# Cross-attention and feed-forward of a decoder layer joined in one block, tokens stationary in the up products

### What does this kernel compute?

```python
def cross(target, source, mask, Wq, bq, Wk, bk, Wv, bv):  # target (4, 256, 512): tokens are channels
    q = einsum('oc,bct->bot', Wq, target) + bq            # 16 heads of 16 channels
    k, v = ...                                            # the same from the source
    dot = mask * (q_h.T @ k_h) / 4 - (1 - mask) * 1e6     # (512, 512) for each head
    return (softmax(dot) * mask) @ v                      # back to (256, 512)

def ffn(x, weight1, weight2, weight3):                    # d_model 512, d_ff 1408
    w1, w2, w3 = [nf4_roundtrip(w) for w in (weight1, weight2, weight3)]
    # nf4_roundtrip: per 64 elements scale = max|w|, double-quantized; nearest of 16 levels; level * scale
    h = silu(x @ w1.T) * (x @ w2.T)
    return h @ w3.T

x = x + attention(layernorm(x), ...)
x = x + cross(layernorm(x), ctx, mask, ...)
x = x + ffn(layernorm(x), weight1, weight2, weight3)
```

### What does the change do?

Both stages become one block whose order the same scheduler makes. Token statistics, normalization and transposes of each half of the tokens come as soon as its quads are done; the up products of a half have its tokens stationary and stream the weights in chunks of 512, 512 and 384 columns, so that the hidden values come out with tokens on the partitions and are transposed (22 transposes) before the down products. Up products still wait for the last exponential. The remainder of the hidden values moves from GpSimd to VectorE; two more of the fifteen steps (6 instead of 4) are found by ScalarE as signs, which takes twelve edge passes from VectorE and gives twelve to ScalarE over six parts. The 33 operations of the twelfth part are ordered by the same scheduler and may come as soon as w1 is turned. The turning of w2 moves from the banks pd to pm and may come before the last exponential; the last quad's exponentials no longer alternate between two pairs of banks. The function `feed_forward` goes, its parts are in the joined function (statistics, norm, silu, product and addition as before, for each half or chunk).

```diff
-STEP_SLOTS, SIGN_SLOTS = 8, 5
-
-SIGN_STEPS = (4, 7, 10, 13)
+STEP_SLOTS, SIGN_SLOTS = 8, 7
+
+SIGN_STEPS = (2, 4, 7, 9, 11, 13)
...
+CHUNKS = [(c, min(c + 512, FF)) for c in range(0, FF, 512)]
+HIDDEN = len(CHUNKS) * TILES
...
-            free = n - 2 if q == QUADS - 1 and p > 1 else n - 1
-            if (p or seen(t, "rows", q)) and (n == 0 or seen(t, "exponent", *dots[free])):
+            if (p or seen(t, "rows", q)) and (n == 0 or seen(t, "exponent", *dots[n - 1])):
...
+        if todo["turn_x"]:
+            x = todo["turn_x"][0]
+            if seen(t, "norm", x) and (seen(t, "w2_take", len(TURNS) - 2) if x == 0 else seen(t, "silu", 1)):
+                todo["turn_x"].pop(0)
+                return do("pe", t, [("turn_x", x)], 0.6, (("turn_x", x), 0.25))
...
+        def up(first):
+            if not todo["up"] or todo["up"][0][0] < first:
+                return False
+            m, side = todo["up"][0]
+            if m % len(CHUNKS) == 0 and not seen(t, "low_x", m // len(CHUNKS)):
+                return False
+            if not seen(t, "exponent", *dots[-1]) or not seen(t, "w2_take", len(TURNS) - 1):
+                return False
+            if m > 1 and not seen(t, ("silu", "hidden")[side], m - 2):
+                return False
+            todo["up"].pop(0)
+            c0, c1 = CHUNKS[m % len(CHUNKS)]
+            return do("pe", t, [("up", m, side)], (c1 - c0) / 512 * 1.75, (("up", m, side), 0.25))
+
+        if up(len(CHUNKS)):
+            return True
+        if todo["w2_turn"] and seen(t, "max", *scores[-1]) and all(seen(t, "join", turned_parts - 1, b) for b in range(last + 1)) and (
+                todo["w2_turn"][0] < 2 or seen(t, "w2_take", todo["w2_turn"][0] - 2)):
+            g = todo["w2_turn"].pop(0)
+            lone[0] += 1
+            return do("pe", t, [("w2", g)], 0.6, (("w2_turn", g), 0.25))
...
+        if todo["last"] and seen(t, "w1_take", len(TURNS) - 1):
+            k = todo["last"].pop(0)
+            return do("dve", t, [("last", k, 0)], LAST_OPS[k], (("last", k), 0.15))
...
-def cross_attention(nc, signals, spent, context, a, x1, ident, identb, nf4, rows_dram, nf4_out, w_raw, w1, w2):
+def cross_attention_and_feed_forward(nc, signals, spent, context, a, x1, ident, identb, nf4, rows_dram, nf4_out, w_raw, w1, w2, out, stored):
...
+        with Scope(nc, "xp") as planes:
+            passed = planes.sb("passed", [P, STEP_SLOTS, PART], BF16)
+        w3 = sb("w3", [P, FT, D], F32R)
...
+        fx = sb("fx", [P, 2, C, P], F32R)
+        of_queries, of_keys = Q[:].rearrange("p h t -> p (h t)"), K[:].rearrange("p h t -> p (h t)")
+        hh, hl = [space[:, 0:FF] for space in (of_queries, of_keys)], [space[:, FF:2 * FF] for space in (of_queries, of_keys)]
+        fxh, fxl = ([fx[:, i], of_keys[:, 2 * FF + D * i:2 * FF + D * (i + 1)].rearrange("p (c t) -> p c t", c=C)] for i in range(2))
+        sil, hf = E[:, 0:2, :], E[:, 2:4, :]
+        nf4.neg, nf4.pos = w_raw[:, 0, 0:PART], w_raw[:, 0, PART:2 * PART]
+        nf4.lev = w_raw[:, 0, 2 * PART:4 * PART].rearrange("p (l n) -> p l n", l=2)
...
-        def dot_banks(t, p):
-
-            return pm if t == QUADS - 1 and p % 2 else pd
+        def up_banks(m):
+
+            return (pd, pm)[m % 2]
...
-                nc.scalar.activation(rows_of(w2, TURNS[g]), two_turned(pd[:, g % 2, :], TURNS[g]), ACT.Copy).then_inc(w2_taken, 1)
+                nc.scalar.activation(rows_of(w2, TURNS[g]), two_turned(pm[:, g % 2, :], TURNS[g]), ACT.Copy).then_inc(w2_taken, 1)
...
+            def take_w3(g):
+                act.wait_ge(w3_ready, g + 1)
+                rows = TURNS[g]
+                nc.scalar.activation(w3[:, rows[0]:rows[-1] + 1, :].rearrange("p r (d q) -> p r q d", q=4),
+                                     ps[:, 1 + g % 2, :].bitcast(BF16)[:, 0:len(rows) * D].rearrange("p (r q d) -> p r q d", r=len(rows), q=4),
+                                     ACT.Copy).then_inc(w3_taken, 1)
+
+            def high_tokens(t):
+                act.wait_ge(f_turned, t + 1)
+                nc.scalar.activation(fxh[t], pm[:, 0, :].rearrange("p (c t) -> p c t", c=C), ACT.Copy).then_inc(fxh_done, 1)
+
+            def silu(m):
+                if m == 0:
+
+                    act.wait_ge(av_done, 4 * QUADS)
+                act.wait_ge(a_ready, m + 1)
+                after(act, hf_done, m - 1)
+                c0, c1 = CHUNKS[m % len(CHUNKS)]
+                nc.scalar.activation(sil[:, m % 2, 0:c1 - c0], up_banks(m)[:, 0, 0:c1 - c0], ACT.Silu).then_inc(sil_done, 1)
+
+            def high_hidden(m):
+                t, n = divmod(m, len(CHUNKS))
+                act.wait_ge(hT_ready, m + 1)
+                c0, c1 = CHUNKS[n]
+                nc.scalar.activation(hh[t][:, c0:c1], pa[:, 0, 0:c1 - c0], ACT.Copy).then_inc(hh_done, 1)
...
+            for t in range(TILES):
+                masked_sum(t)
+                root(t)
...
+            def low_hidden(m):
+                t, n = divmod(m, len(CHUNKS))
+                dve.wait_ge(hh_done, m + 1)
+                c0, c1 = CHUNKS[n]
+                V.tensor_tensor(hl[t][:, c0:c1], pa[:, 0, 0:c1 - c0], hh[t][:, c0:c1].bitcast(F32), ALU.subtract).then_inc(hl_done, 1)
+
+            def add_output(t):
+                dve.wait_ge(y_ready, t + 1)
+                V.tensor_tensor(x1[:, t, :], ps[:, t, :], x1[:, t, :], ALU.add).then_inc(y_done, 1)
+
+            def last_part(j):
+                if j == 0:
+                    dve.wait_ge(w1_ready, len(TURNS))
+                    dve.wait_ge(w3_in, 16)
+                else:
+                    dve.wait_ge(last_step, j if j == 1 or j > 27 else j - 1)
+                nf4_operation(nc, CROSS_END, j, part(CROSS_END), nf4).then_inc(last_step, 1)
...
+                    pe.wait_ge(pm_done, SCORE_SLOTS * QUADS)
+                after(pe, w2_taken, g - 1)
+                turn_rows(pm[:, g % 2, :], w_raw[:, 1], TURNS[g]).then_inc(w2_ready, 1)
+
+            def turn_w3(g):
+                if g == 0:
+                    pe.wait_ge(part_joined, len(SUM_BANKS) * (CROSS_END - ATT_PARTS))
+                    pe.wait_ge(last_step, NF4_OPS)
+                after(pe, w3_taken, g - 1)
+                for r in TURNS[g]:
+                    for q in range(4):
+                        at = ((r - TURNS[g][0]) * 4 + q) * P
+                        last = nc.tensor.transpose(ps[:, 1 + g % 2, :].bitcast(BF16)[:, at:at + P],
+                                                   w_raw[:, 2, q * FF + r:q * FF + r + (P - 1) * FT + 1:FT], identb[:])
+                last.then_inc(w3_ready, 1)
+
+            def turn_tokens(t):
+                pe.wait_ge(f_xn, t + 1)
+                if t == 0:
+                    pe.wait_ge(w2_taken, len(TURNS) - 1)
+                else:
+                    pe.wait_ge(sil_done, 2)
+                for c in range(C):
+                    last = nc.tensor.transpose(pm[:, 0, c * P:(c + 1) * P], fxn[:, c * P:(c + 1) * P], ident[:])
+                last.then_inc(f_turned, 1)
+
+            def up(m, side):
+
+                t, n = divmod(m, len(CHUNKS))
+                if n == 0:
+                    pe.wait_ge(fxl_done, t + 1)
+                if m == 0 and side == 0:
                     pe.wait_ge(exp_done, PAIRS_OF_QUAD * QUADS)
-                after(pe, w2_taken, g - 1)
-                turn_rows(pd[:, g % 2, :], w_raw[:, 1], TURNS[g]).then_inc(w2_ready, 1)
+                    pe.wait_ge(w2_taken, len(TURNS))
+                after(pe, (sil_done, hf_done)[side], m - 1)
+                c0, c1 = CHUNKS[n]
+                k = 0
+                for x in (fxh, fxl):
+                    for c in range(C):
+                        last = mm(up_banks(m)[:, side, 0:c1 - c0], x[t][:, c, :], (w1, w2)[side][:, c, c0:c1], start=k == 0, stop=k == 2 * C - 1)
+                        k += 1
+                last.then_inc((a_ready, b_ready)[side], 1)
+
+            def turn_hidden(m):
+                pe.wait_ge(hf_done, m + 1)
+                if m == 0:
+                    pe.wait_ge(raw_done, QUADS)
+                else:
+                    pe.wait_ge(hl_done, m)
+                for f in range(blocks_of(CHUNKS[m % len(CHUNKS)])):
+                    last = nc.tensor.transpose(pa[:, 0, f * P:(f + 1) * P], hf[:, m % 2, f * P:(f + 1) * P], ident[:])
+                last.then_inc(hT_ready, 1)
+
+            def down(m):
+                t, n = divmod(m, len(CHUNKS))
+                c0, c1 = CHUNKS[n]
+                pe.wait_ge(hl_done, m + 1)
+                pe.wait_ge(w3_taken, len(TURNS) if t else 2 * n + 2)
+                if n == 0:
+                    pe.wait_ge(part_joined, len(SUM_BANKS) * (CROSS_END - ATT_PARTS))
+                for h in (hh, hl):
+                    for f in range(c0 // P, c1 // P):
+                        last = mm(ps[:, t, :], h[t][:, f * P:(f + 1) * P], w3[:, f, :], start=h is hh and f == 0, stop=h is hl and f == FT - 1)
+                if n == len(CHUNKS) - 1:
```

(133 more changed lines are left out.)

202 lines of the change are left out of this document (19 added, 183 removed).

### Where does the old version spend its time?

The page is one execution under the profiler, slowest core; times in us unless marked ns, Lnnn a source line. Parts: engine busy times, 40 slices in busy tenths (PEclk is TensorE's granted clock), DMA queues, the critical chain, the costliest instruction groups (busy, mean ns, idle before and its releaser), DMA issues. The chain is left out here.

```text
span 479.1 us, 6538 instructions; the slowest of 8 cores (470.5 to 479.1 us)
## 1 busy us (share of the span) xinstructions
PE 392.8 (82%) x1904; PEld 239.3 (50%) x1904; DVE 368.2 (77%) x517; ACT 140.9 (29%) x219; POOL 67.1 (14%) x74
## 2 busy tenths in 40 slices
PE   0878986399889998898898646999999969858985
PEld 0323465377655865486547413433333313428974
DVE  2278689959997898879899877878797863768841
ACT  0210120011211121111213124527657646813650
POOL 1002005005300421042114320000001000100430
PEclk9997999789979999999997786599999979986988
DMA  7579694731204200120426444720000000000001
GB/s 198 196 232 275 210 339 155 215 118 68 111 0 149 89 1 1 60 88 1 123 67 87 47 103 143 181 114 0 24 2 23 2 22 1 23 1 1 2 0 44
DMA packets 14404, 42.14 MB, mean 88 GB/s; under 512 B 4968, under 2 KB 5680, under 8 KB 11684
## 3 DMA queue, kind: packets, MB, share of 16 engines
q1 hardware_dynamic: 13940, 41.38, 28.8%
q10 hardware_dynamic: 432, 0.36, 0.3%
HBM read 34.95 MB, written 2.55 MB: 78 GB/s over the span
## 5 line engine op out<-in xcount | busy, mean ns | idle before, releaser
L1717 PE MATMUL x_ps<-x_passed,x_step_ident 128*128 128x512 bf16 (+1 forms) x198 | 60.7, 380 | 7.5 <-DVE x_passed L1520 6.0
L923 PE MATMUL a_pj<-a_xT,ae_chunks 128*128 128x256 f32 x256 | 64.5, 412 | 2.0 <-DMA ae_chunks<-in_wqk 2.0
L923 PEld LDWEIGHTS a_pj<-a_xT,ae_chunks 128*128 128x128 f32 x256 | 52.3, 209 | 10.6 <-issue 2.6
L1585 DVE TENSOR_REDUCE x_mx<-x_pm 128x2 f32<-128x1024 f32 x28 | 34.3, 1224 | 10.8 <-PE x_pm L1670 10.6
L1520 DVE TENSOR_SCALAR x_passed<-w_raw 128x1408 bf16<-128x1408 bf16 x66 | 30.9, 519 | 14.9 <-PE x_ps L1717 14.8
L1717 PEld LDWEIGHTS x_ps<-x_passed,x_step_ident 128*128 128x128 bf16 x198 | 18.4, 99 | 42.2 <-issue 31.4
L877 PE MATMUL a_pj<-ae_chunks,a_xT 128*128 128x512 f32 x64 | 33.6, 682 | 6.3 <-DMA ae_chunks<-in_wg 4.5
L1437 ACT ACTIVATE x_E<-x_pd 128x1024 f32<-128x1024 f32 x28 | 28.5, 1018 | 25.0 <-PE x_pd L1690 24.8
L1447 ACT ACTIVATE x_signs<-w_raw,x_middles 128x1408 bf16<-128x1408 bf16 x24 | 34.4, 1460 | 1.8 <-DVE w_raw L138 0.9
L166 DVE TENSOR_TENSOR a_pos<-a_pos,a_lev 128x1408 bf16<-128x1408 bf16 x30 | 29.5, 985 | 0.0
L877 PE MATMUL a_pj<-ae_wv,a_xT 128*128 128x512 f32 x64 | 29.2, 602 | 0.0
(11 more groups left out here) (215 smaller groups left out, 697.3 us busy)
## 6 DMA issues: line engine op xcount, KB each, us to landing
ae_chunks<-in_wqk SPq DMA_DIRECT2D x8, 1024.0 KB, 10.8
ae_chunks<-in_wg SPq DMA_DIRECT2D x4, 1024.0 KB, 9.8
ae_wv<-in_wv SPq DMA_DIRECT2D x4, 1024.0 KB, 9.6
a_wo<-in_wo SPq DMA_DIRECT2D x4, 1024.0 KB, 6.9
a_lev<-in_w SPq DMA_DIRECT2D x3, 704.0 KB, 6.2
a_aw<-in_w SPq DMA_DIRECT2D x3, 704.0 KB, 6.2
a_wt<-in_w SPq DMA_DIRECT2D x5, 352.0 KB, 3.3
weights_scratch<-a_wt SPq DMA_DIRECT2D x5, 352.0 KB, 2.3
```

The source lines that it names most:

```text
L923: last = mm(pj[:, j % 2, b * T:(b + 1) * T], w[:, c, j * P:(j + 1) * P], xT[:, c, :], start=c == 0, stop=c == C - 1)
L1585: V.reduce_max(mx[:, u % 2, at:at + 9:8], score_banks(u, p)[:], AX_X).then_inc(pm_done, 1)
L1717: step = mm(level_sum[:, c0:c1], step_ident[:, j], ring[:, n % (SIGN_SLOTS if signed else STEP_SLOTS), c0:c1], start=j == 0, stop=j == STE ...
```

### How long did it take before?

| quantity | value |
|---|---|
| time, median of 3 | 481.69 us (480.33 to 482.87) |
| profiled execution | 480.67 us, span of its slowest core 479.1 us |
| spans of the cores | 470.5 to 479.1 us, granted clock 0.908 to 0.918 |
| busy share: PE, DVE, ACT, POOL | 82%, 77%, 29%, 14% |
| 300 to 380 us: PE busy, DVE busy, ACT busy | 77.32, 66.58, 45.95 us |
| 380 to 400 us: PE, DVE, ACT; PE clock | 15.75, 9.75, 11.75 us; 0.83 |
| 400 to 420 us: PE, DVE, ACT; PE clock | 18.02, 14.30, 14.58 us; 1.00 |
| 420 to 440 us: PE, DVE, ACT; PE clock | 12.22, 14.26, 3.09 us; 0.74 |
| 440 to 460 us: PE, DVE, ACT; PE clock | 17.90, 18.20, 11.89 us; 0.97 |
| 460 to 479.1 us: PE, DVE, ACT; PE clock | 13.75, 2.66, 4.00 us; 0.86 |
| last exponential begins, last weighted sums begin | 405.47, 406.86 us |
| last feed-forward product begins, last addition ends | 471.07 (group of 11), 474.55 us |

### Did it help?

New time over old: 0.9721, so faster.

The changed kernel takes 467.88 us (median of 4, 467.25 to 468.52) against 481.02 us: ratio 0.9721, 95% interval 0.9688 to 0.9754, 13.1 us faster. The profiled execution took 467.63 us; its slowest core has a span of 466.1 us, the cores lie between 454.8 and 466.1 us.

What follows compares the result with a forecast made beforehand. TensorE was taken to bound the kernel from 300 us on. The terms -9.9 - 2 - 2 - 2 + 3 gave about -13 us, -14 us with the shorter w2 copy wait: 467 us, range 459 to 476 us.

Steps and rivals of the forecast that it cites:

- 9.9 us of waits at the seam between the stages: TensorE's waits between the stages for normalized tokens (5.1 us), their remainder (2.7) and the twelfth weight part (2.1) go: -9.9 us.
- The shorter wait for the w2 copies: TensorE's wait for the w2 copies gets shorter, which takes the forecast gain from about 13 us to 14 us.
- the lower clock costs 2 us: From 420 to 440 us TensorE's granted clock is 0.74, counted as 2 us of slower products to be saved.
- idle time under the last quad gives 2 us: VectorE's idle 14.6 us under the last quad and TensorE's idle 4.3 us from 380 to 400 us give 2 us.
- streaming 512 columns in place of 256 gains 2 us: Streaming 512 columns instead of 256 takes some 0.01 us from each of 176 products: 2 us saved.
- the transposes of the hidden values cost 3 us: The 22 added transposes of hidden values on TensorE cost 3 us at full clock.
- the added signs on ScalarE and the passes taken from VectorE do not set the end: Twelve signs of 1.46 us move to ScalarE, twelve passes of 0.52 us leave VectorE; neither sets the end.
- the last chain: The kernel's closing sequence of chunk, transposes, down products, addition and store stays as it was.
- The rival: ScalarE's 17.5 us of added signs and one bank pair hold up TensorE, w3's copies come late: 485 us; slower 0.06.

### Why was the prediction right, and where its terms missed?

**The main cause.** The kernel gained 13.1 us (481.02 to 467.88 us) because TensorE no longer stands idle or at the lower clock between the heads (the attention of the last quads) and the feed-forward. From the last weighted sums to the last addition, 65.1 us became 37.8 us (medians of the cores). On the slowest core TensorE's idle time in that stretch was 11.9 us and is 0.2 us, its granted clock was 0.90 and is 1.00 (1.2 and 2.4 GHz are its two levels), and 13.6 us of edge sums and w2's turns moved under the heads, which grew by 8.1 us (median). Two parts of the change are each needed. With neither half normalized before the heads were done, the stretch took 51.3 us and a profiled execution 479.93 us. With the twelfth weight part's operations held back until the last exponential, it took 61.3 us and the kernel was 2.9% slower than before. The other parts (the tokens stationary, the moved turns of w2, the remainder of the hidden values on VectorE) were not taken back one by one, so their shares are not shown.

**The forecast that 9.9 us of waits at the seam between the stages would go: right.** No wait of TensorE above 0.2 us is left after the heads. The shorter wait for the w2 copies, for which the forecast took another 1 us, was worth 0.7 us: TensorE waited that long for a copy at 416.60 us before.

**The forecast that the lower clock costs 2 us: too small.** It was read from 20 us only. Four products at the lower clock took 0.86 us, at full clock 0.48 us, and the clock fell a second time in the wait for the twelfth part. The timeline of TensorE before:

```profile
434.16 1.05 PE L1922 MATMUL f_pa<-f_xl,w_w 128*128 128x256 f32 x4
435.02 1.05 PE L1922 MATMUL f_pa<-f_xh,w_w 128*128 128x256 f32 x4
...
459.21 1.35 PE L1909 MATMUL f_pt<-q_identb,w_raw 128*128 128x128 bf16 x11 [2.10 <-DVE w_raw L173]
460.32 1.20 PE L1922 MATMUL f_pa<-f_xh,w_w 128*128 128x256 f32 x4
461.32 1.05 PE L1922 MATMUL f_pa<-f_xl,w_w 128*128 128x256 f32 x4
```

From these spacings and those of the same products at full clock, the lower clock cost about 4.5 us after the heads, an estimate. It had also fallen under the last quad, behind waits of 1.3 and 2.9 us; in this window of the kernel before it stands at 0.50 with TensorE busy throughout, which cost another 2.7 us by the same kind of estimate:

```profile
388.00:393.50 5.50, 5.41 (x17) 1.37 (x18) 2.98 (x7) 1.62 (x2) 0.00 (x0) 0.50 0.11 42
```

With both halves normalized together behind the heads, sixteen up products took 5.6 us right after the waits, where they take 3.8 us without: there too the waits cost more than their own time.

**The forecast that idle time under the last quad gives 2 us: too small.** On the slowest cores TensorE's idle time under the heads fell from 6.9 to 3.5 us, by 3.4 us.

**The forecast that streaming 512 columns in place of 256 gains 2 us: wrong.** Eight up products of 512 columns take 1.96 us with the hand-over to the next banks (437.13 to 439.09 us), 0.245 us each, and two of 256 took 0.24 us. The 96 up products take 21.8 us (64 of 0.245, 32 of 0.19), the 176 before took 21.5 us (32 in 3.91 us, from 439.77 to 443.68 us). The 0.01 us per product that the forecast counted on is not there to be saved, and no run shows it. The Trainium skill, page "TensorE: Matmul & The Clock Gate", section "Wait — 56ns, not 53.3ns?", gives N / 2.4 GHz plus about 2.5 ns at full clock, by which two of 256 columns and one of 512 differ by 2.5 ns. The traces agree that width gains next to nothing, though their products take longer than the 216 ns of that rule for 512 columns: 229 ns with eleven in a row (2.52 us from 466.03 to 468.55 us, before) and 245 ns with the hand-over.

**The forecast that the transposes of the hidden values cost 3 us: 2.1 us.** The six groups of them, 22 in all, take 0.24 to 0.44 us each at full clock.

**The forecast that the added signs on ScalarE and the passes taken from VectorE do not set the end: wrong.** With ScalarE finding four of a part's fifteen steps as signs instead of six, the changed kernel lost 2.3%, most of the gain. VectorE was the second limit under the heads, 85.0 us busy of 93.9. With four signs the twelfth part ended 25.4 us after the last weighted sums, not 4.2, and w3's turns (its transposes on TensorE) fell behind the up products. Leaving eight of VectorE's operations out as well, 5.6 us of work, gave 2.4 us back in the stretch after the heads, and ranking w3's turns higher another 1.9 us. The remaining 7.0 us are leftover sums, a wait with the lower clock behind it, and down products that come all at the end. How these would share the cost had VectorE's passes alone changed, stays open. In the kernel before the two more signs gave 2.7 us.

**The forecast that the last chain stays: wrong by 3.2 us.** From the last addition to the end 5.2 us became 8.4 us, as GpSimd clears 72 semaphores in the closing block instead of 23. With 50 of them cleared while the second half was still computing it was 4.9 us.

**The rival** (the added signs on ScalarE and the single pair of banks for the last exponentials hold TensorE's fixed order up in the heads) did not come in the form feared, but the signs did hold TensorE up once. From 380 us to the last weighted sums it waited once for more than 0.2 us, 1.3 us for an exponential. Ahead of the first weighted sums it has a new wait, here on the slowest core:

```profile
309.12 1.62 DVE L138 TENSOR_TENSOR w_raw<-w_raw,n_inv 128x1408 bf16<-128x1408 bf16 x1 [4.80 <-DMA w_raw<-in_w]
312.02 0.79 PE L1927 MATMUL x_pd<-c_K,x_Q 53*128 53x512 f32 x2 [4.50 <-DVE x_mx L1780]
```

VectorE comes to the first operation of the next weight part before its weights have landed, waits there, and the row maxima that TensorE needs stand behind it. All cores of the five kernels with six signs have this wait, of 1.0 to 4.5 us, and no core of the five with four signs has it; there the maxima do not stand behind such a wait. From cross-attention's first product to the first weighted sums the cores' median is 34.8 to 36.2 us with six signs and 33.8 to 34.5 us with four. What it would bring to put the maxima ahead was not tried.

So the total came out at 13 us for a forecast of 14 partly by errors that cancel: some 5 us more from the clock and 1.4 us more from idle time under the heads, nothing from the width, 0.9 us less for the transposes, 3.2 us given back at the end and 3.5 us by the later start of the heads in the profiled execution. That the number was so near is in part luck; the mechanism, a filled seam, is what the runs show.

### What carries over to other kernels?

Where a long dependent chain (division, norm, split) separates two dense stages, split the data so that one half's products cover the other's chain, and check that everything else those products' successors need is finished by then: here a VectorE task ending 25 us after the heads instead of 4 undid most of the gain. In a fixed order such a lateness can grow, because what misses its slot comes behind a whole block of products. Look also at the first operation behind a load: if it comes up before the load has landed, everything behind it on that engine waits too. Merging blocks also merges their clean-up: clear what is done while the engines still work.

### What was not expected?

- Clearing a semaphore on GpSimd costs about 0.07 us at the kernel's end (49 more took 3.2 us, 50 fewer saved 3.5 us).
- Four signs instead of six, 6.3 us more of VectorE work, cost 11.3 us after the heads in the changed kernel, and 2.7 us in all in the kernel before.
- The signs that relieve VectorE also made TensorE wait in one place, 1.0 to 4.5 us: VectorE stood before a load that had not landed, with the row maxima behind it.
- The order of TensorE's list alone cost 2 to 3 us: with four signs the twelfth part was done at 442.3 us, and w3's turns began at 446.0 us, behind up products.
